# Source rows fetched while the sort runs and scattered to their sorted places, and two sets of loads moved to ScalarE's queue, in a four-layer graph kernel

## The edit

After the keys are known, GpSimd gathers the source row of every edge in its original order (40 gathers of 125 rows, 24 of them ahead of the gathers from the table and 16 behind), through six buffers of one tile each. SyncE stores each to a DRAM tensor XO, and afterwards loads the tiles back into the same buffers. Once the ranks are known GpSimd scatters each tile to its ranks in a DRAM tensor XS, so that XS holds the source rows in the sorted order. In layer 0 SyncE loads `ms` from XS with plain DMAs; the gathers of `ms` by GpSimd remain in layer 1 only. The keys' broadcast and the weights are issued by ScalarE, ahead of its other instructions, and no longer by SyncE.

```diff
--- before.py
+++ after.py
@@ -561,7 +561,11 @@
         keyrow = [sb(f"keyrow{i}", [R, E], I32) for i in range(2)]
         key, scaled, hi, lo = (sb(n, [R, 2, TILES]) for n in ("key", "scaled", "hi", "lo"))
         hiB, loB = sb("hiB", [R, 2, TILES], BF16), sb("loB", [R, 2, TILES], BF16)
-        keyU = sb("keyU", [R, TILES], U32)
+        keyU, rankU = sb("keyU", [R, TILES], U32), sb("rankU", [R, TILES], U32)
+        XB, EARLY = 6, 24
+        xb = [sb(f"xb{i}", [R, D]) for i in range(XB)]
+        s_xg, s_xo, s_xl, s_xs = ([sem(f"{n}{i}") for i in range(XB)] for n in ("s_xg", "s_xo", "s_xl", "s_xs"))
+        s_rank = sem("s_rank")
         count, countB = sb("count", [R, LO]), sb("countB", [R, LO], BF16)
         tri, below, identB = sb("tri", [R, R]), sb("below", [R, R]), sb("identB", [R, R], BF16)
         order, node = sb("order", [R, TILES]), sb("node", [R, LO])
@@ -616,11 +620,19 @@
         def _(e):
             for i in range(2):
                 e.dma_start(inI[:, i, :], keys[i].rearrange("(t p) -> t p", p=R)).then_inc(s_in, 16)
-            for i in range(2):
-                e.dma_start(keyrow[i][:], keys[i].unsqueeze(0).broadcast_to([R, E])).then_inc(s_krow, 16)
-            load_weights(e, K, A, W, *tables)
-            e.wait_ge(s_tab, 1)
-            e.dma_start(S["tab"].rearrange("(p a) w -> p a w", p=R), tabS[:]).then_inc(s_tabD, 16)
+            for t in range(TILES):
+                if t == EARLY:
+                    e.wait_ge(s_tab, 1)
+                    e.dma_start(S["tab"].rearrange("(p a) w -> p a w", p=R), tabS[:]).then_inc(s_tabD, 16)
+                e.wait_ge(s_xg[t % XB], 16 * (t // XB + 1))
+                e.dma_start(S["XO"][t * R:(t + 1) * R, :], xb[t % XB][:]).then_inc(s_xo[t % XB], 16)
+            for t in range(TILES):
+                e.wait_ge(s_xo[t % XB], 16 * (t // XB + 1))
+                if t < XB:
+                    e.wait_ge(s_xo[t], 16 * ((TILES - 1 - t) // XB + 1))
+                else:
+                    e.wait_ge(s_xs[t % XB], 16 * (t // XB))
+                e.dma_start(xb[t % XB][:], S["XO"][t * R:(t + 1) * R, :]).then_inc(s_xl[t % XB], 16)
             e.wait_ge(s_zero, 1)
             for i in range(2):
                 e.dma_start(S["seg"][i:i + 1, 0:1], zero[0:1, :]).then_inc(s_seg, 16)
@@ -634,6 +646,8 @@
             weights_there(e, W, *tables)
             e.wait_ge(s_seg, 128)
             e.wait_ge(s_listD, 16)
+            for i in range(XB):
+                e.wait_ge(s_xs[i], 16 * ((TILES - 1 - i) // XB + 1))
 
         @block.gpsimd
         def _(e):
@@ -663,12 +677,26 @@
             e.drain()
             e.sem_inc(s_const, 1)
             e.wait_ge(s_key, 1)
+
+            def ends(first, after):
+                for t in range(first, after):
+                    if t >= XB:
+                        e.wait_ge(s_xo[t % XB], 16 * (t // XB))
+                    e.indirect_dma_start(xb[t % XB][:], None, A["x"],
+                                         bass.IndirectOffsetOnAxis(ap=keyU[:, t:t + 1], axis=0)).then_inc(s_xg[t % XB], 16)
+            ends(0, EARLY)
             e.wait_ge(s_tabD, 16)
             for t in range(TILES):
                 e.indirect_dma_start(gotS[:, t, :], None, S["tab"],
                                      bass.IndirectOffsetOnAxis(ap=keyU[:, t:t + 1], axis=0)).then_inc(s_got, 16)
+            ends(EARLY, TILES)
             e.wait_ge(s_deg, 1)
             e.tensor_tensor(dinv[:], deg[:], half[:], ALU.pow).then_inc(s_dinv, 1)
+            e.wait_ge(s_rank, 1)
+            for t in range(TILES):
+                e.wait_ge(s_xl[t % XB], 16 * (t // XB + 1))
+                e.indirect_dma_start(S["XS"], bass.IndirectOffsetOnAxis(ap=rankU[:, t:t + 1], axis=0),
+                                     xb[t % XB][:], None).then_inc(s_xs[t % XB], 16)
 
         @block.tensor
         def _(e):
@@ -743,6 +771,9 @@
 
         @block.scalar
         def _(e):
+            for i in range(2):
+                e.dma_start(keyrow[i][:], keys[i].unsqueeze(0).broadcast_to([R, E])).then_inc(s_krow, 16)
+            load_weights(e, K, A, W, *tables)
             for t in range(TILES):
                 e.wait_ge(s_hi, t + 1)
                 if t >= 2:
@@ -876,6 +907,9 @@
             e.tensor_scalar(noden[:], node[:], -1.0, None, ALU.mult)
             e.drain().then_inc(s_lp, 1)
             e.tensor_tensor(rank[:], first[:], tie[:], ALU.add)
+            e.drain()
+            e.tensor_copy(rankU[:], rank[:, 0, :])
+            e.drain().then_inc(s_rank, 1)
             e.wait_ge(s_got, 16 * TILES)
             e.tensor_scalar(deg[:, 0, :], gotS[:, :, 2], 1.0, None, ALU.add)
             e.tensor_scalar(deg[:, 1, :], gotD[:, 2, :], 1.0, None, ALU.add)
@@ -1182,7 +1216,7 @@
         nm = [sb(f"nm{i}", [R, J]) for i in range(2)]
         s_mr, s_nm = ([sem(f"{n}{i}") for i in range(2)] for n in ("s_mr", "s_nm"))
         s_own, s_line, s_io = ([sem(f"{n}{i}") for i in range(OWN)] for n in ("s_own", "s_line", "s_io"))
-        s_ms, s_im = ([sem(f"{n}{i}") for i in range(3)] for n in ("s_ms", "s_im"))
+        s_ms, s_im, s_xs = ([sem(f"{n}{i}") for i in range(3)] for n in ("s_ms", "s_im", "s_xs"))
         s_ow, s_x1, s_ie, s_ea = ([sem(f"{n}{i}") for i in range(2)] for n in ("s_ow", "s_x1", "s_ie", "s_ea"))
         s_st = [sem(f"s_st{i}") for i in range(YS)]
         s_seg, s_sg, s_bv, s_Tm, s_To, s_V, s_q, s_k, s_v, s_al, s_pr, s_ea_, s_ed = (sem(n) for n in (
@@ -1210,7 +1244,9 @@
             return r % half + half * layer(r) + 1
 
         def score_nth(q):
-            return sum(1 for s in range(2 * half) if score_use(s) <= q and score_use(s) % 3 == q % 3)
+
+            first = q - q % (2 * half)
+            return sum(1 for c in range(first, q + 1) if c % 3 == q % 3)
 
         def own_there(e, r):
             e.wait_ge((s_own if layer(r) == 0 else s_line)[r % OWN], owned[r])
@@ -1235,6 +1271,10 @@
                     e.wait_ge(s_st[before_it % YS], stored[before_it])
                     move(e, own[r % OWN], rows_of(S["X1"], stored_row(r)), s_line[r % OWN])
                 s = score_in.get(k + 2)
+                if s is not None and s < half:
+                    if s >= 3:
+                        e.wait_ge(s_Tm, s - 2)
+                    move(e, ms[s % 3], rows_of(S["XS"], s), s_xs[s % 3])
                 if s is not None and s >= half:
                     e.wait_ge(s_Tm, score_use(s - 2) + 1)
                     e.wait_ge(s_st[s % YS], stored[s])
@@ -1270,15 +1310,13 @@
                 if rp is not None:
                     ln_pool(e, K, LA[rp % 2], rp // 2 + 1)
                 s = score_in.get(k + 2)
-                if s is not None:
+                if s is not None and s >= half:
                     q = score_use(s)
-                    if q >= 3:
-                        e.wait_ge(s_Tm, q - 2)
+                    e.wait_ge(s_Tm, q - 2)
                     if s == half:
                         for i in range(YS):
                             e.wait_ge(s_st[i], max(stored[c] for c in range(2 * half) if c % YS == i))
-                    fetch(A["x"] if s < half else S["X1"], K["srcU0" if s < half else "m1s"], s % half, im[q % 3],
-                          ms[q % 3], s_im[q % 3], score_nth(q), s_ms[q % 3])
+                    fetch(S["X1"], K["m1s"], s % half, im[q % 3], ms[q % 3], s_im[q % 3], score_nth(q), s_ms[q % 3])
                 if s is not None:
                     if s >= 2:
                         e.wait_ge(s_Tm, score_use(s - 2) + 1)
@@ -1334,7 +1372,7 @@
                 s = score_in.get(k + 1)
                 if s is not None:
                     q = score_use(s)
-                    e.wait_ge(s_ms[q % 3], 16 * J * score_nth(q))
+                    e.wait_ge((s_xs if s < half else s_ms)[q % 3], (32 if s < half else 16 * J) * score_nth(q))
                     turned((s, "m", 0), ms[q % 3], 0)
                     turned((s, "m", 1), ms[q % 3], 1)
                     e.wait_ge((s_ow if s < half else s_x1)[s % 2], fetched[s])
@@ -2274,6 +2312,7 @@
     S = dict(
         seg=scratch("seg", [2, E + 1]), tab=scratch("tab", [N, 4]), list=scratch("list", [2 * E, 1]),
         seg16=scratch("seg16", [2, E + 1], BF16),
+        XO=scratch("XO", [E, D]), XS=scratch("XS", [E, D]),
         X1=scratch("X1", [2 * E, D]), X2=scratch("X2", [2 * E, D]), X3=scratch("X3", [2 * E, D]),
         X2s=scratch("X2s", [2 * E, D]), X3s=scratch("X3s", [2 * E, D]),
         H=[None] + [scratch(f"H{i}", [2 * E, D]) for i in range(1, 3)],
```

## What the kernel has to compute

```python
# x [20000, 256], src and dst [5000], edge_attr_64 [5000, 64], all f32 or int32
def layer0(x, src, dst):                       # H = 4 heads of C = 64
    q = (x @ Wq + bq).reshape(N, H, C)
    k = (x @ Wk + bk).reshape(N, H, C)
    v = (x @ Wv + bv).reshape(N, H, C)
    alpha = einsum('ehc,ehc->eh', q[dst], k[src]) / sqrt(C)
    a = softmax of alpha over the edges that share a dst
    agg = segment_sum(a[:, :, None] * v[src], dst, N)
    out = gelu(agg.reshape(N, 256) + (x @ Wskip + bskip))
    return layernorm(out) * gamma + beta_ln

x = layernorm(x + layer0(x, src, dst))
x = layernorm(x + layer1(x, src, dst, edge_attr_64))   # attention with 8 heads, edge terms
x = layernorm(x + layer2(x, src, dst))                 # three mean-aggregating steps
x = layernorm(x + layer3(x, src, dst))                 # three normalized convolutions
```

## The kernel as it stood

| | before |
|---|---|
| median of 3 runs | 3684.54 us (3677.08 to 3686.88) |
| profiled execution | 3694.56 us, span 3692.7 us |
| TensorE matmul busy | 2904.5 us, 79% |
| VectorE busy | 2076.9 us, 56% |
| GpSimd busy | 1990.5 us, 54% |
| ScalarE busy | 949.4 us, 26% |
| granted TensorE clock, mean | 0.86 |
| sort and its attached work | 0 to about 274 us |
| dense stage | about 288 to 1324 us |
| first source gather of layer 0 | 1326.9 us |

### Its profile

One profiled execution on the slowest core, in us unless ns is written; L12 is line 12 of the kernel. 1 busy time (PEld: TensorE's weight loads), 2 busy tenths in 40 slices (PEclk: granted clock), 3 DMA queues, 4 the chain that ended last, 5 costly groups with the idle time before them and its releaser, 6 DMA issues. The chain is left out here.

```text
span 3692.7 us, 37793 instructions
## 1 busy us (share of the span) xinstructions
PE 2904.5 (79%) x11677; PEld 1987.9 (54%) x11677; DVE 2076.9 (56%) x4865; ACT 949.4 (26%) x1625; POOL 1990.5 (54%) x2034
## 2 busy tenths in 40 slices
PE   5685999999999948856285857897997899999421
PEld 4463565555555536646284636786663556666211
DVE  8975666666666214588626953654462441255365
ACT  0051222222222212322231112232332332222221
POOL 1505677777776357645681248743666641033586
PEclk9896999999999978868675558998998999999755
DMA  4000010010110023222440237664656765244443
GB/s 136 2 2 23 18 22 21 21 21 23 23 23 12 17 72 81 72 56 68 119 113 27 69 111 211 179 180 127 169 136 191 200 187 138 67 115 126 116 125 88
DMA packets 303166, 323.60 MB, mean 88 GB/s; under 512 B 99697, under 2 KB 254360, under 8 KB 302378
## 3 DMA queue, kind: packets, MB, share of 16 engines
q0 software_dynamic: 117120, 115.20, 12.8%
q1 hardware_dynamic: 111832, 124.56, 12.5%
q10 hardware_dynamic: 74060, 81.94, 7.5%
HBM read 197.20 MB, written 123.30 MB: 87 GB/s over the span
## 5 line engine op out<-in xcount | busy, mean ns | idle before, releaser
L55 PE MATMUL l_ring<-l_owT,k_W 128*128 128x500 f32 x640 | 276.6, 591 | 11.1 <-DVE l_owT L2188 11.1
L308 PE MATMUL dense_ring<-dense_g,k_W 128*128 128x500 f32 x640 | 271.5, 582 | 0.0
L2174 DVE TENSOR_TENSOR_SCAN l_agg<-l_seg,l_carry,l_ring 128x500 f32<-128x500 bf16 x140 | 167.0, 1240 | 147.3 <-PE l_ring L2015 138.2
L2015 PE MATMUL l_ring<-k_ident,l_ms 125*128 125x125 f32 x560 | 87.4, 310 | 192.2 <-DVE l_ms L2161 189.2
L1936 POOL DMA_INDIRECT l_ow<-X,l_io x160 | 202.4, 1265 | 51.2 <-issue 35.4
L55 PEld LDWEIGHTS l_ring<-l_owT,k_W 128*128 128x128 f32 x640 | 122.0, 193 | 152.3 <-issue 139.8
L374 ACT ACTIVATE dense_g<-dense_ring,k_b 128x500 f32<-128x500 f32 x160 | 108.2, 676 | 343.9 <-PE dense_ring L308 343.8
L308 PEld LDWEIGHTS dense_ring<-dense_g,k_W 128*128 128x128 f32 x640 | 121.6, 190 | 139.0 <-issue 138.0
L2098 ACT ACTIVATE l_owT<-l_ring 128x500 f32<-128x500 f32 x180 | 94.7, 585 | 385.5 <-PE l_ring L2003 381.3
L2015 PEld LDWEIGHTS l_ring<-k_ident,l_ms 125*128 125x128 f32 x560 | 74.5, 162 | 211.6 <-DVE l_ms L2161 198.8
L2003 PE MATMUL l_ring<-k_ident,l_ow 125*128 125x125 f32 x880 | 121.3, 288 | 77.0 <-DMA l_ow<-X,l_io 73.5
(11 more groups left out here) (444 smaller groups left out, 7319.3 us busy)
## 6 DMA issues: line engine op xcount, KB each, us to landing
X<-l_y ACTq DMA_DIRECT2D x40, 448.0 KB
H<-l_y ACTq DMA_DIRECT2D x40, 448.0 KB
l_ow<-H SPq DMA_DIRECT2D x40, 448.0 KB
G<-l_y ACTq DMA_DIRECT2D x20, 896.0 KB
l_ow<-G SPq DMA_DIRECT2D x20, 896.0 KB
l_own<-X SPq DMA_DIRECT2D x20, 448.0 KB
X2s<-l_ow SPq DMA_DIRECT2D x20, 448.0 KB
l_res<-X2s SPq DMA_DIRECT2D x20, 448.0 KB
```

The source lines that it names most:

```text
L55: mm = e.matmul(out, w[:, k, m * P:(m + 1) * P], xT[:, k, :], start=first and k == 0, stop=last and k == blocks - 1)
L308: mm = e.matmul(ring[:, slot[n], 0:C], wt[:, k, m * P:(m + 1) * P], xin[:, k, :], start=k == 0, stop=k == nb - 1)
L2015: mm = e.transpose(bank((n, "m", b))[:, j * R:(j + 1) * R], rows(ms[q % 3], n)[:, j, b * P:(b + 1) * P], K["ident"][0:R, 0:R])
L2174: e.tensor_tensor_scan(a[:, b, :], sg[:, c * C:(c + 1) * C], bank((n, "m", b))[:, 0:C], carry[:, b:b + 1], ALU.mult, ALU.add).then_inc(s_e ...
```

## On the chip

New time over old: 1.0052, so slower.

| | before | after |
|---|---|---|
| median of 7 runs | 3686.31 us | 3700.3 us |
| range | 3677.08 to 3690.81 us | 3699.09 to 3710.43 us |
| profiled execution | 3694.56 us, span 3692.7 us | 3700.3 us, span 3698.3 us |
| ratio after to before | | 1.0052 (95% interval 1.004 to 1.0064) |

The change makes the kernel slower, by 14 us if the medians are compared and by 19 us by the ratio. Of the two places where it acts, the sort lost about 53 us and layer 0 gave 37 us back.

A forecast was written before the change was run, and what follows sets the result against it. GpSimd was taken to set layer 0's score-stage pace, and the sort's rounds to wait for ScalarE's first copy of hs. 3684.5 - 35 (layer 0) + 25 (sort) + 1 (added DMAs) = about 3675 us, between 3650 and 3702 us.

The forecast's parts named there:

- the hand-off: Sort: ScalarE issues broadcast and weights ahead of its first copy of hs, so the rounds begin later; counted as 25 us.
- perhaps 1 us more: Sort: adding the source rows' DMAs next to the broadcasts and weights costs perhaps 1 us.
- Layer 0: Layer 0 score stage: 40 gathers off GpSimd remove roughly 40 us of TensorE's waits, less new waits; 35 us back.
- The scatters fit: Sort: early gathers, reloads and 40 scatters (60 us of GpSimd after the rank) fit into 114 us of GpSimd's idle time.
- The strongest way to the other side: Source gathers and stores slow the weight loads; sort ends 35 us late, layer 0 gains only 20 us: 3699 us.
- the better case: Whole kernel: faster by over 0.3%, chance 0.46, against 0.33 for within 0.3% and 0.21 for slower.
- a traffic term: Sort: the cost of the added DMAs beside the broadcasts and weights, put at perhaps 1 us.

## Afterwards

### Why the prediction was wrong

**The end of the sort: the mechanism of the hand-off was right, the price of the added work was not.** I predicted that ScalarE would stand in the issues of the broadcast and the weights as SyncE had, and so release the 40 rounds of the sort 25 us late. With this hand-off alone, and no early rows, the kernel took 3706.84 us against 3682.61 us, 24 us slower, and the first copy of hs (which ScalarE makes and each round needs) came at 70.0 us instead of 39.05 us. But in the changed kernel it came at 95.1 us. The step that failed is the term that gave the added DMAs "perhaps 1 us more". Up to then the changed kernel differs from the one with the hand-off alone by its gathers and stores of source rows, and by the table's store and gathers that come later for them. These gathers and stores cost 25 us: the last weight issue ended at 93.8 us instead of 68.7 us.

How they cost it is shown only in part. Three stretches of the DMA engines: the first row is of the kernel with the hand-off alone, whose DMAs were nearly all through soon after 70 us; the other two are of the changed kernel (columns: stretch, its length, busy us and count of TensorE, its weight load, VectorE, ScalarE and GpSimd, granted clock, DMA share, GB/s):

```profile
56.00:68.00 12.00, 0.00 (x0) 0.00 (x0) 0.00 (x0) 0.00 (x0) 6.25 (x5) 1.00 0.98 320
```

```profile
56.00:68.00 12.00, 0.00 (x0) 0.00 (x0) 0.00 (x0) 0.00 (x0) 6.90 (x7) 1.00 0.57 147
...
80.00:94.00 14.00, 0.00 (x0) 0.00 (x0) 0.00 (x0) 0.21 (x1) 4.16 (x4) 1.00 0.93 306
```

From 80 to 94 us the DMA engines of the changed kernel are nearly full, 24 us later than with the hand-off alone, and the last 10 of the 25 us were lost on the way through such a stretch. The other 15 us had been lost before it, as the issue of the weight Wq shows, with the hand-off alone and in the changed kernel:

```profile
54.81 0.46 ACTq L206 DMA_DIRECT2D k_Wq<-in_L_gnn_Wq_dram  x1
```

```profile
69.90 0.46 ACTq L206 DMA_DIRECT2D k_Wq<-in_L_gnn_Wq_dram  x1
```

In that part the DMA share was 0.57 (56 to 68 us), so full DMA engines do not explain it; what held ScalarE's queue there stays open.

The Trainium skill says in "DMA: Bandwidth & Descriptors", section "Issuing engines are not separate DMA queues", that DMAs of all issuing engines end up on the same 16 DMA engines and interleave there. The 25 us agree with that as far as they go: DMAs that GpSimd and SyncE issued made ScalarE's later. The same section calls the issuing time "usually small relative to the DMA itself"; here one issue of a 125 KB load held ScalarE's queue for 36.35 us, and the measurement decides.

**The main cause of the outcome.** The added work in the sort cost more than layer 0 gave back. In the changed kernel ScalarE could do no copy before its last weight was issued, at 93.8 us, and the sort ended 56 us later (329.84 instead of 273.99 us), of which 53 us were left at the start of layer 0, where I had counted 26. The hand-off alone put that start off by 21.6 us. The source rows' work without it (the broadcast back on SyncE, the weights issued after the copies of hs) put it off by 30.5 us, which I had priced at 1 us. With only the weights issued after those copies, and everything else of the change in place, the first hs came at 47.3 us, the rank at 155.6 us instead of 197.8 us, and the kernel took 3682.52 us, the time of the kernel before (ratio 0.9996). So freeing ScalarE was worth some 20 us; the sort's last work on VectorE still came 34 us late (303.7 instead of 269.4 us): the rank came 10 us late, and VectorE then waited 23.1 us for GpSimd, as told below.

**Layer 0: right in size, in part by luck.** I predicted 35 us back from taking 40 gathers off GpSimd, from some 40 us of waits of TensorE less what new waits take. The stage from the last index to the softmax took 217.4 us instead of 254.8 us, 37 us less; with the weights moved it took 217.9 us, and with the hand-off alone, where the gathers are still there, 254.4 us. TensorE's waits for the two gathered tiles fell by 27 us only (39.9 to 13.0 us). The remaining 10 us came with fewer pauses of TensorE and a higher granted clock: of seven 25 us stretches of the stage (from 1355 us before, from 1390 us after) one stood at the full 1.00 (2.4 GHz) before and four did after. That the clock gave these 10 us was only read, not tested, and I had not counted on it.

**The scatters fit: true of the end, wrong for what stood ahead of it.** I counted GpSimd's idle time of 114 us behind the rank as room for the rows' work. In the changed kernel the scatters went from 212.3 to 294.0 us, over 80 us instead of the 60 us counted, and GpSimd still stood 34.69 us before the sort's end, as the sort was late. But the gathers ahead of them were in the way. Once ScalarE was free, VectorE waited 23.1 us for dinv (the degrees to the power of -0.5, computed by GpSimd), which stood behind 16 gathers. With dinv moved ahead of them too the kernel took 3669.19 us against 3688.89 us, ratio 0.9944, and GpSimd's scatters were last to end. I also wrote that the table of the nodes could be stored before its old time. It was stored at 94.31 us instead of 67.99 us, since SyncE issues it behind 24 stores of source rows, each of which waits for its gather; with the hand-off alone it was stored at 51.6 us. This cost nothing in the changed kernel, but with ScalarE free and the broadcast back on SyncE VectorE waited 10.36 us for the gathers from that table.

**The strongest way to the other side** that I named was a slowing of the loads that ScalarE stands behind, with the sort 35 us late and layer 0's gain held to 20 us: 3699 us. The first half was the right thing to name, but the sort was 53 us late at layer 0, and layer 0 kept its full gain. The two misses partly cancel, and 3699 us lies near the measured 3700.3 us by that accident. I gave the better case the larger weight on a traffic term that no row had priced.

### What to carry to other kernels

Before loads are handed to a compute engine's queue, read when the old queue got through issuing them, and not only how long a single issue takes: everything that stands behind them in that engine's program starts then. If the same change also adds traffic, price that instant again: here it moved by 25 us. Issue what is not needed soon behind the engine's first urgent work, and let what another engine waits for (here dinv) go ahead of bulk gathers on the same engine.

### What the runs showed that was not expected

- One issue of a 125 KB load held its queue for 24.86 us on SyncE before, and for 31.99 us (hand-off alone) and 36.35 us (after) on ScalarE, always a few issues behind the two 2441.4 KB broadcasts. With the weights issued from 147 us on, long after the broadcasts, the same issue that took 36.35 us took 0.36 us:

```profile
148.12 0.36 ACTq L195 DMA_DIRECT2D k_bias<-in_L_gnn_bias_dram  x1
```

- The keys' two small loads came 8 us later when the broadcasts were issued from the other queue at the same moment: VectorE's first cast stood at 2.7 us before, and at 10.7 us after and 11.0 us with the hand-off alone. With the broadcast behind them on the same queue again, the hs copies began at 39.1 us, as before.
- The six row buffers did not keep GpSimd going beside the broadcasts. In the kernel after, one of its gathers of source rows waited 21.86 us for a store, while the DMA share from 24 to 40 us was 0.41 and 0.30:

```profile
45.13 1.21 POOL L685 DMA_INDIRECT prep_xb<-in_x_dram,prep_keyU  x1 [21.86 <-DMA XO<-prep_xb]
```

What held these stores at such a share was not tried and stays open.
